# Attention with three banks for row scores and three for single heads' key scores, and the maximum added on TensorE

**Profiler page.** One profiled execution on the slowest core, in us unless ns is written; L12 is line 12 of the kernel. 1 busy time (PEld: TensorE's weight loads), 2 busy tenths in 40 slices (PEclk: granted clock), 3 DMA queues, 4 the chain that ended last, 5 costly groups with the idle time before them and its releaser, 6 DMA issues.

```text
span 676.6 us, 9172 instructions
## 1 busy us (share of the span) xinstructions
PE 584.0 (86%) x3331; PEld 435.7 (64%) x3331; DVE 412.1 (61%) x1004; ACT 301.3 (45%) x431; POOL 172.7 (26%) x184
## 2 busy tenths in 40 slices
PE   2689999999999738999937788999999999998997
PEld 1556565655656325877725575778787878786866
DVE  5677778878878351233215986785568845862340
ACT  3335555455455511344313444562556444752351
POOL 4302222163162362000026854321410041001100
PEclk9779999999999958999978898999999999999999
DMA  5726332154130035484210100000000000000000
GB/s 136 223 98 194 110 111 78 32 162 120 32 92 3 18 122 198 136 248 140 70 36 24 34 20 2 10 22 1 0 16 1 0 1 16 0 1 1 16 1 16
DMA packets 45645, 43.02 MB, mean 64 GB/s; under 512 B 4256, under 2 KB 34976, under 8 KB 45600
## 3 DMA queue, kind: packets, MB, share of 16 engines
q1 hardware_dynamic: 43264, 37.96, 18.7%
q0 software_dynamic: 2048, 4.20, 2.0%
q10 hardware_dynamic: 288, 0.27, 0.2%
HBM read 25.64 MB, written 16.78 MB: 63 GB/s over the span
## 4 chain that ended last, share of the span: by engine, by line
PE 63%; DVE 12%; issue 9%; ACT 6%; POOL 5%; DMA 3%; SPq 1%; DVEq 0%; POOLq 0%; ACTq 0%
PE ps L1844 6%; PE ps L1866 5%; PE ps L1797 5%; PE ps L1569 5%; PE ps L1540 4%; PE ps L1867 4%; PE ps L1947 4%; PE ps L1943 4%; PE ps L1944 4%; PE ps L1788 4%; PE ps L1870 4%; PE ps L1557 3%; DVE pm L977 3%; PE ps L1860 2%; DMA XS<-xs_dram 2%
## 5 line engine op out<-in xcount | busy, mean ns | idle before, releaser
L977 DVE TENSOR_REDUCE pm<-ps 128x4 f32<-128x512 f32 x160 | 104.4, 686 | 26.5 <-PE ps L1543 14.5
L667 ACT ACTIVATE PT<-ps 128x768 f32<-128x768 f32 (+1 forms) x96 | 84.4, 883 | 78.3 <-PE ps L1557 76.8
L535 POOL TENSOR_SCALAR_AFFINE_SELECT PT<-PT 128x512 f32<-128x512 f32 x64 | 40.0, 637 | 148.2 <-ACT PT L667 146.8
L1540 PE MATMUL ps<-KP,QS 128*128 128x512 f32 x160 | 67.6, 452 | 4.1 <-DVE pm L977 2.4
L1557 PE MATMUL ps<-QM,KP 128*128 128x512 f32 (+3 forms) x256 | 60.9, 340 | 0.7 <-DVE QM L991 0.7
L1569 PE MATMUL ps<-PT,V 128*32 128x128 f32 (+3 forms) x512 | 44.6, 442 | 9.7 <-POOL PT L535 9.7
L747 ACT ACTIVATE HT<-ps,cols 128x640 f32<-128x640 f32 x32 | 25.4, 795 | 55.0 <-PE ps L1788 55.0
L1540 PEld LDWEIGHTS ps<-KP,QS 128*128 128x128 f32 x160 | 29.3, 193 | 31.9 <-DVE pm L977 28.8
L1557 PEld LDWEIGHTS ps<-QM,KP 128*128 128x128 f32 x256 | 39.7, 191 | 9.4 <-issue 4.1
L1345 DVE TENSOR_TENSOR_SCAN zero<-decay,OG 128x512 f32<-128x512 f32 x32 | 44.8, 1401 | 1.1
L510 POOL TENSOR_TENSOR rstd<-veps,mhalf 128x4 f32<-128x4 f32 x11 | 12.7, 1158 | 110.2 <-DVE veps L914 110.1
(11 more groups left out here) (279 smaller groups left out, 1306.0 us busy)
## 6 DMA issues: line engine op xcount, KB each, us to landing
qk_dram<-HL SPq DMA_DIRECT2D x24, 256.0 KB
QS<-qk_dram SPq DMA_DIRECT2D x16, 256.0 KB
KP<-qk_dram SPq DMA_DIRECT2D x64, 64.0 KB
W<-in_eW SPq DMA_DIRECT2D x16, 256.0 KB
xs_dram<-zero SPq DMA_DIRECT2D x4, 640.0 KB, 3.4
XS<-xs_dram SPq DMA_DIRECT2D x8, 320.0 KB, 5.0
ys_dram<-zero SPq DMA_DIRECT2D x8, 320.0 KB, 2.9
whole_h_w<-in_h_w SPq DMA_DIRECT2D x2, 1024.0 KB, 9.8
```

Of the source, the lines that this page charges most:

```text
L535: g.affine_select(out=diag, in_=diag, pattern=[[0, 4], [1, P]], compare_op=ALU.is_ge, fill=0.0, base=0, channel_multiplier=-1).then_inc(se ...
L667: act.activation(PT[:, 2 * i:2 * i + 2, a:z], ps[:, 2 * (n % 2) + 2:2 * (n % 2) + 4, 0:z - a], ACT.Exp, scale=float(DK) ** -0.5).then_inc( ...
L977: v.tensor_reduce(pm[:, t, k, :], bank[n % 2].rearrange("p (i n) -> p i n", n=P), AXX, ALU.max).then_inc(pair_free[n % 2], 1)
L1540: mm = pe.matmul(to, QS[:, G % 2, t * P:(t + 1) * P], KP[:, G % 3, k, :, :].rearrange("p i n -> p (i n)"), start=True, stop=t != k)
```

**Old kernel.**

| | before |
|---|---|
| three runs, us | 677.4, 679.67, 679.87 (median 679.67) |
| profiled execution, us | 678.3 |
| its span in the profile, us | 676.6 |
| mean granted TensorE clock | 0.954 |
| TensorE busy (share of the span) | 584.0 us (86%) |
| VectorE busy | 412.1 us (61%) |
| ScalarE busy | 301.3 us (45%) |
| GpSimd busy | 172.7 us (26%) |

**Reference program.**

```python
def _L0_attn_ref(x, WQ, WK, WV, WO):
    Q, K, V = (heads(WQ), heads(WK), heads(WV))          # 16 heads of D_K = 8
    score = jnp.einsum('bhqd,bhkd->bhqk', Q, K) / jnp.sqrt(D_K)
    score = score + mask                                 # -inf above the diagonal
    score = score - jnp.max(score, axis=-1, keepdims=True)
    score = jnp.exp(score)
    score = score / jnp.sum(score, axis=-1, keepdims=True)
    out = jnp.einsum('bhqk,bhkd->bhqd', score, V)
    return out.transpose(0, 2, 1, 3).reshape(B, S, E) @ WO
x = x + _L0_attn_ref(_layernorm(x), WQ, WK, WV, WO)
...
```

**Change tried.** The row scores get a ring of three banks, and the key scores a ring of three banks that each hold one head's unit, so a window has twelve key units and twelve exponentials where it had six. TensorE's order alternates row and key products; the last two key units and the value product of the second key block of window w move into window w+1, and the first two row products of window w+2 into window w. A product of the identity and the queries now adds the queries to the transposed maximum in PSUM, and ScalarE copies the sum out (`take_max`); VectorE's `add_max` is gone. The four multiplications of `normalise` become one.

```diff
-NKU = 2 * NK
+NKU = 4 * NK
+ROWB = 3
+KEYB = 3
...
 def exp_unit(w, n):
-    c, i = n // 2, n % 2
+    c, i = n // 4, n % 4
...
-    act.activation(PT[:, 2 * i:2 * i + 2, a:z], ps[:, 2 * (n % 2) + 2:2 * (n % 2) + 4, 0:z - a], ACT.Exp,
+    act.activation(PT[:, i, a:z], bank[ROWB + n % KEYB][:, 0:z - a], ACT.Exp,
                    scale=float(DK) ** -0.5).then_inc(exp_done, 1)
+def take_max(G):
+    act.wait_ge(tp_full, TURNS["max", G] + 1)
+    act.activation(QM[:, G % 2, :], tp_bank, ACT.Identity).then_inc(tp_free, 1)
...
-def add_max(G):
-    v.wait_ge(tp_full, TURNS["max", G] + 1)
-    v.tensor_tensor(QM[:, G % 2, :], QS[:, G % 2, :].bitcast(F32), tp_bank, ALU.add).then_inc(tp_free, 1)
...
 def one_bank(what, G):
     n = RING[what, G]
-    if n >= 2:
-        pe.wait_ge(pair_free[n % 2], n // 2)
-    return bank[n % 2]
+    if n >= ROWB:
+        pe.wait_ge(row_free[n % ROWB], n // ROWB)
+    return bank[n % ROWB]
...
 def key_scores(w, n):
-    if NKU * w + n >= 2:
-        pe.wait_ge(exp_done, NKU * w + n - 1)
-    for a in range(2):
-        for j in KC[c]:
...
+    if NKU * w + n >= KEYB:
+        pe.wait_ge(exp_done, NKU * w + n - KEYB + 1)
+    for j in KC[c]:
+        at = OFF[j] - OFF[KC[c][0]]
+        mm = pe.matmul(bank[ROWB + n % KEYB][:, at:at + SEQ - j * P], KP[:, w % 3, j, i, :],
+                       QM[:, w % 2, j * P:SEQ], start=True, stop=True)
     mm.then_inc(ts_full, 1)
...
 def turn_max(G):
     claim("max", G)
     pe.wait_ge(mx_done, G + 1)
+    pe.matmul(tp_bank, identr[:, :], QS[:, G % 2, :], start=True, stop=False, skip_group_check=True)
     for t in range(TB):
-        mm = pe.transpose(tp_bank[:, t * P:(t + 1) * P],
-                          MX[:, t, :, :].rearrange("p i c -> p (i c)").bitcast(F32), ident)
+        mm = pe.matmul(tp_bank[:, t * P:(t + 1) * P], MX[:, t, :, :].rearrange("p i c -> p (i c)"),
+                       identr[:, :], start=False, stop=True, skip_group_check=True)
     mm.then_inc(tp_full, 1)
```

More of the change, by code:

```diff
@@ L65, in _turns @@
 def _turns():
-    at = {("max", 0): 0}
+    at = {}
     for w in range(NW):
         before, g = w // NG - 1, w % NG
+        at["max", w] = len(at)
         if before >= 0 and g:
@@ L75, in _turns @@
             at[("turn", None, "logits")[g], before] = len(at)
-        if w + 1 < NW:
-            at["max", w + 1] = len(at)
     return at
@@ L288, in build @@
         rs_full = sem("rs_full")
-        pair_free = [sem(f"pair_free{s}") for s in range(2)]
+        row_free = [sem(f"row_free{s}") for s in range(ROWB)]
         parts, halves = sem("parts"), sem("halves")
@@ L530, in select @@
             def select(w, c):
-                g.wait_ge(exp_done, NKU * w + 2 * c + 2)
+                g.wait_ge(exp_done, NKU * w + 4 * c + 4)
                 for j in KC[c]:
@@ L657, in round_halves @@
                     act.wait_ge(rs_full, n + 1)
-                    act.activation(HL[:, a, 0, :], bank[n % 2], ACT.Identity).then_inc(parts, 1)
+                    act.activation(HL[:, a, 0, :], bank[n % ROWB], ACT.Identity).then_inc(parts, 1)
             def exp_unit(w, n):
-                c, i = n // 2, n % 2
+                c, i = n // 4, n % 4
                 js = KC[c]
@@ L697, in _ @@
                 b, g = w // NG, w % NG
+                take_max(w)
+                if w:
+                    exp_unit(w - 1, 10)
+                    exp_unit(w - 1, 11)
                 exp_unit(w, 0)
@@ L700, in _ @@
                     take_turn("turn2", b - 1, xn2T[:, :])
+                exp_unit(w, 1)
+                exp_unit(w, 2)
+                exp_unit(w, 3)
                 if w:
@@ L704, in _ @@
                     split_v(b)
-                exp_unit(w, 1)
-                exp_unit(w, 2)
-                exp_unit(w, 3)
+                exp_unit(w, 4)
+                exp_unit(w, 5)
+                exp_unit(w, 6)
+                exp_unit(w, 7)
                 if g == 0 and b + 1 < NB:
                     round_halves(b + 1)
+                exp_unit(w, 8)
                 if b and g == 0:
                     take_turn("turn", b - 1, OT[:, :])
[L712 to L717, removed]
+                exp_unit(w, 9)
+            exp_unit(NW - 1, 10)
+            exp_unit(NW - 1, 11)
+            act.wait_ge(pv_done, TB * (NW - 1) + 2)
+            act.wait_ge(tp_full, TURNS["out", NW - 2] + 1)
+            act.activation(OG[:, 0:2 * P], bank[6][:, 0:2 * P], ACT.Identity).then_inc(og_last, 1)
             def take_last(h, n, dst):
@@ L966, in make_halves @@
                     v.wait_ge(parts, 2 * b + a + 1)
-                    v.tensor_tensor(HL[:, a, 1, :], bank[n % 2], HL[:, a, 0, :].bitcast(F32),
+                    v.tensor_tensor(HL[:, a, 1, :], bank[n % ROWB], HL[:, a, 0, :].bitcast(F32),
                                     ALU.subtract).then_inc(halves, 1)
                     v.wait_ge(halves, 2 * b + a + 1)
-                    v.sem_inc(pair_free[n % 2], 1)
+                    v.sem_inc(row_free[n % ROWB], 1)
             def row_max(G, u):
@@ L976, in row_max @@
                 v.wait_ge(rs_full, n + 1)
-                v.tensor_reduce(pm[:, t, k, :], bank[n % 2].rearrange("p (i n) -> p i n", n=P),
-                                AXX, ALU.max).then_inc(pair_free[n % 2], 1)
+                v.tensor_reduce(pm[:, t, k, :], bank[n % ROWB].rearrange("p (i n) -> p i n", n=P),
+                                AXX, ALU.max).then_inc(row_free[n % ROWB], 1)
             def minus_max(G):
-                for m in (8, 9):
-                    v.wait_ge(pair_free[RING[m, G] % 2], RING[m, G] // 2 + 1)
+                for m in (7, 8, 9):
+                    v.wait_ge(row_free[RING[m, G] % ROWB], RING[m, G] // ROWB + 1)
+                if G:
+                    v.wait_ge(tp_full, TURNS["max", G - 1] + 1)
                 link(v.tensor_reduce(mx[:, :, :], pm[:, :, :, :].rearrange("p t k i -> p t i k"), AXX, ALU.max))
@@ L999, in normalise @@
                 link(v.reciprocal(rd, o[:, :, :, DK]))
[L1000 to L1004, removed]
+                v.tensor_tensor(
+                    O[:, :, g * 32:(g + 1) * 32].rearrange("p t (i k) -> p t i k", k=DK), o[:, :, :, 0:DK],
+                    rden[:, :].rearrange("p (t i a) -> p t i a", t=TB, a=1).to_broadcast([P, TB, 4, DK]),
+                    ALU.mult).then_inc(tp_free, 1)
             def tail_of(b):
@@ L1086, in _ @@
             minus_max(0)
-            add_max(0)
             for w in range(NW):
@@ L1095, in _ @@
                     row_max(w + 1, 1)
+                    row_max(w + 1, 2)
                 if b and g == 1:
@@ L1100, in _ @@
                 if rows_next:
-                    row_max(w + 1, 2)
                     row_max(w + 1, 3)
+                    row_max(w + 1, 4)
                 if b and g == 1:
@@ L1105, in _ @@
                 if rows_next:
-                    row_max(w + 1, 4)
                     row_max(w + 1, 5)
+                    row_max(w + 1, 6)
+                    row_max(w + 1, 7)
                 if w:
@@ L1110, in _ @@
                 if rows_next:
-                    for m in range(6, 10):
-                        row_max(w + 1, m)
-                if rows_next:
+                    row_max(w + 1, 8)
+                    row_max(w + 1, 9)
                     minus_max(w + 1)
@@ L1121, in _ @@
                     choose()
+                    spread()
                 if b and g == 3:
                     place()
[L1124 to L1128, removed]
                     count()
@@ L1547, in key_scores @@
             def key_scores(w, n):
-                c, i = n // 2, n % 2
+                c, i = n // 4, n % 4
                 if n == 0:
                     pe.wait_ge(tp_free, TURNS["max", w] + 1)
-                if NKU * w + n >= 2:
-                    pe.wait_ge(exp_done, NKU * w + n - 1)
-                for a in range(2):
-                    for j in KC[c]:
-                        at = OFF[j] - OFF[KC[c][0]]
-                        mm = pe.matmul(ps[:, 2 * (n % 2) + 2 + a, at:at + SEQ - j * P], KP[:, w % 3, j, 2 * i + a, :],
-                                       QM[:, w % 2, j * P:SEQ], start=True, stop=True)
+                if NKU * w + n >= KEYB:
[4 more added lines that the diff above has]
+                                   QM[:, w % 2, j * P:SEQ], start=True, stop=True)
                 mm.then_inc(ts_full, 1)
@@ L1649, in _ @@
             pe.wait_ge(vc0, NB)
-            turn_max(0)
+            row_scores(1, 0)
+            row_scores(1, 1)
             for w in range(NW):
@@ L1653, in _ @@
                 rows_next = w + 1 < NW
+                turn_max(w)
+                if w:
+                    key_scores(w - 1, 10)
                 if rows_next:
-                    row_scores(w + 1, 0)
-                    row_scores(w + 1, 1)
+                    row_scores(w + 1, 2)
+                if w:
+                    key_scores(w - 1, 11)
+                    values(w - 1, 1)
```

(34 more changed lines are left out.)

**Estimate beforehand.** No engine was taken as full; TensorE, the busiest, waited about 2.2 us per window for row banks and masks. Saving about 0.9 us in each of 15 windows, 13.5 us, gave 666 us, range 656 to 677 us.

**Effect.** Run time went down by 1.6%.

The kernel takes 667.84 us (median of four runs, 667.12 to 670.0) where the kernel before takes 679.4 us (four runs, 677.4 to 679.87): a ratio of 0.9841, 95% interval 0.981 to 0.9871. The profiled executions took 668.27 and 678.3 us, with spans of 666.5 and 676.6 us.

The account below looks back on a forecast made before the run.

Parts of the forecast that it names:

- the third bank: Row scores: a third row bank lets TensorE run a row score further ahead, against 20.2 us of waits for row maxima.
- the 2.2 us: Each of some 13.8 windows, 40 to 235 us: TensorE's weight loads wait for row banks and masks, 30.3 us over 155.
- The saving for VectorE: VectorE's loop of about 9 us per window: the change takes off 0.69 us, the query addition.
- 0.9 us in a window, over 15 windows: Attention windows: half to two thirds of 2.2 us of waits go, less TensorE's added product; 13.5 us in all.
- What was thought to hide the gain: Fuller windows: masks and scatters on GpSimd may hide some of the 13.5 us.
- What ScalarE and TensorE pay: Per window: half exponentials of about 0.49 and 0.60 us, 0.6 us to round queries, one TensorE product of about 0.25 us.
- ScalarE's sum for a window: ScalarE per window: 6.4 us of exponentials, 0.6 us rounding and sums near 0.6 us make 7.6 us, below the period.
- The delay of the last key units: Window's edge: delaying the last key units and value product fills TensorE's waits for masks, 10.1 us over 155 us.
- The feared late load: Row scores of the window after next wait for keys loaded late; 0.6 us net lost per window, about 689 us.

**Why the prediction came out, and where its sum did not.**

**The outcome.** The forecast was 666 us within 656 to 677, a gain of 13.5 us; measured were 667.84 us for 679.4, a ratio of 0.9841. That the total came so close is in part luck. The windows of attention, from which the whole forecast was added up, gave 9.01 us in the profiled executions; 2.57 us came before and behind them and 1.47 us were lost in the first expert, and neither was a term of the sum.

**The main cause** is the third bank for row scores, freed by key units of one head, so that TensorE does not wait until VectorE has taken a maximum. With the third row bank alone taken out of the changed kernel, the time is 686.87 us, 1.18% longer than before the change. In the old order of every engine, with the addition moved and the multiplications merged in both, the old banks take 678.17 us and the new ones 671.41 us; the waits of row products' weight loads for row maxima are 18.3 us (60 to 215 us) there with the old banks and 3.1 us (60 to 205 us) with the new. From the first transposes of a maximum to the experts' first product, the profiled executions take 226.42 us before the change, 225.88 us with the old banks and the addition moved, 217.12 us with the new banks too, and 215.13 us with the new order on top. What the third bank and the single-head units are worth apart was not run in the old order; in the new order the units alone, with two row banks, give no gain (the 686.87 us). Through the whole change the waits for row maxima fall from 20.2 us (60 to 215 us) to 6.5 us (60 to 205 us). The Trainium skill, in "Perfetto Trace Analysis", section "Optimization Strategy", says that a gap that keeps coming back on the engine that should be saturated can mean too little SBUF or PSUM for the next tile; the waits of TensorE's weight loads for a row bank agree with that, 38 of up to 1.0 us before the change and 9 after it.

**What bound the kernel.** The prediction said that no engine was full and that TensorE lost about 2.2 us of each window to waits for row banks and masks. In the quiet windows (1 to 3, in which no other batch is finished or projected) no engine was full: TensorE was busy for 10.37 of 11.20 us, and after the change for 10.24 of 10.24. But the 2.2 us were waits of weight loads, which overlap products. (They also come from dividing by quiet windows of 11.2 us; the twelve windows from 62.03 to 209.22 us take 12.27 us on average, which makes it 2.4 us.) TensorE's products themselves waited for 8.0 us in the same 155 us, and mostly for masks; these are the waits of the value products (L1569) and the row products (L1540) before the change:

```profile
PE ps L1569 <- POOL PT L535: 6.5, 11, 0.7
PE ps L1540 <- DVE pm L977: 1.5, 3, 0.7
```

In the quiet window from 73.23 to 84.43 us, nearly all of the idle 0.83 us is one such wait for a mask:

```profile
83.64 0.85 PE L1569 MATMUL ps<-PT,V 128*32 128x384 f32 x8 [0.74 <-POOL PT L535]
```

The window became 0.96 us shorter, and 1.06 us (10.14 us) with the addition left on VectorE, which is more than was idle. So the recorded busy time held lost time too. The likely reason stands in the timeline before: products in close order start about 0.23 us apart though each is recorded with 0.39 us (77.75, 77.99, 78.21 us), and a row product whose weights came late is recorded with 0.50 us (81.19 us). The wait for the mask went with the new order, not with the third bank: in the old order the new banks leave 0.64 us idle in a quiet window of 10.97 us, 0.6 us of it such a wait.

**The saving for VectorE.** The prediction put the removal of 0.69 us from VectorE's loop beside the third bank. By itself it is worth nothing that can be measured: the old kernel with only the addition moved and the normalisation's multiplications merged has a ratio of 0.9981 (0.9958 to 1.0004). With the addition put back on VectorE the changed kernel takes 670.56 us, a ratio of 0.9849 that is not told from the whole change; the merged multiplications were never undone by themselves. Over the whole attention TensorE, not VectorE, was the engine to relieve. The windows in which the experts' ranks are made (7 and 11) are the exception: there VectorE works on the ranks too (busy 10.57 of 12.39 us in window 7 before the change), and moving the addition goes with about 1 us in each, 22.94 us for 24.75 in both with only the addition moved and the multiplications merged, and 21.37 us for 23.36 in the changed kernel, where a row product of window 7 waits 1.15 us for a maximum if VectorE adds. In the quiet windows of the old kernel it costs instead (34.42 us for 33.61 in three).

**The step of the sum that failed** is "0.9 us in a window, over 15 windows", 13.5 us. The 0.9 us is right for the three quiet windows (0.97 us each), and the windows gave 9.01 us in all, unevenly: 1.69 us in each of the two where the experts' ranks are made, 1.72 us in the first, and next to nothing in the others. The 1.72 us are not a removed wait: in the first window the granted clock was 0.77 before and 1.00 after, and a value product had moved out of it. In the two windows with ranks about 1 us of the 1.69 is the moved addition. Two reasons for the poor windows are in the rows. In some of those where the batch before is finished, TensorE was full already (11.27 of 11.27 us in window 6, 12.69 of 12.78 us in window 4); but in window 5 it was idle for 1.56 us before and is for 0.83 us still, which was not followed. And where the next batch is projected, the new order made a wait of its own: the projected queries and keys hold two of the three row banks until ScalarE rounds them, and two exponentials whose key scores are now made behind the projection stand before that rounding; TensorE stands for 0.98 us and window 4 grew from 12.78 to 13.60 us. With the rounding placed two exponentials earlier, window 4 takes 12.81 us, and the windows that begin a batch 38.16 us for 39.94.

**What was thought to hide the gain.** The prediction named GpSimd's masks and scatters. No TensorE wait for a mask is left from 60 to 205 us after the change; what hides it is TensorE's own work and the held row banks.

**What ScalarE and TensorE pay** was sized well: half exponentials forecast at 0.49 and 0.60 us measured 0.493 and 0.597 us, the rounding 0.6 us measured 0.599, and the added product 0.25 us measured 0.23 us from its start to the next. ScalarE's sum for a window, 7.6 us, came out high: it was busy for 6.75 us of a quiet one. The delay of the last key units was credited with covering masks; with it undone alone the kernel takes 671.3 us, 3.5 us more (5.65 us more in the windows), and no wait for a mask comes back: TensorE's weight loads then wait 6.7 us for ScalarE's copy of the queries.

**The feared late load** did not come, in which the first row scores of the window after next would wait for their queries and keys: from 60 to 205 us after the change, no wait of TensorE names a transfer.

**Around the windows** lies the rest. The first transposes of a maximum came 0.29 us sooner, and the stretch from the last ones to the experts' first product took 41.47 us for 43.75, so that this product began 11.58 us sooner (252.67 us for 264.25); but the second expert's began only 10.11 us sooner and the span ended 10.1 us sooner. The missing 1.47 us are lost to TensorE's clock in the first expert.

**What to carry to other kernels.**

When the engine with the most work stands in short, regular waits for another engine to read a bank, take the bank before the work: halving the unit of one ring freed a bank for the other and gave most of the gain, while shortening the reader's loop by 0.69 us gave nothing in the sum. Waits of weight loads are not that engine's idle time; sum such a gain only over the stretches in which its products wait, reading each stretch by itself, and look for whoever else takes banks from the ring (here a projection that held two of three until a late rounding).

**What the runs showed of the hardware that was not expected.**

A stage that ends sooner can cost the next one its clock. Behind the attention TensorE is little busy (3.15 us from 230 to 240 us after the change) and its granted clock falls to 0.50, that is to the lower of its two levels (1.2 of 2.4 GHz); twenty spare products stand ahead of the experts. Before the change the first expert's first sixteen products ran at full clock (1.00 from 264.25 to 268.90 us); this is TensorE's timeline from the spare products on, and behind it the stretch by engine, with the granted clock as the third number from the end:

```profile
253.27 7.39 PE L1806 MATMUL ps<-identr 128*128 128x512 f32 x20 [2.64 <-issue]
262.40 0.77 PE L1779 MATMUL ps<-const,XS 128*128 128x128 f32 x5 [1.75 <-DMA XS<-xs_dram]
264.25 4.65 PE L1788 MATMUL ps<-XST,W 128*128 128x320 f32 x16 [1.08 <-DVE XST L1246]
```

```profile
260.00:265.00 5.00, 2.17 (x11) 1.32 (x11) 0.89 (x2) 0.00 (x0) 0.00 (x0) 1.00 0.89 251
```

After the change the same sixteen products take 6.12 us, at a granted clock of 0.50 in their first 2.33 us (252.67 to 255 us). The same two views, the second with a stretch from before the spare products too:

```profile
241.62 6.59 PE L1829 MATMUL ps<-identr 128*128 128x512 f32 x20 [2.64 <-issue]
250.46 0.77 PE L1802 MATMUL ps<-const,XS 128*128 128x128 f32 x5 [2.25 <-DMA XS<-xs_dram]
252.67 6.12 PE L1811 MATMUL ps<-XST,W 128*128 128x320 f32 x16 [1.44 <-DVE XST L1254]
```

```profile
230.00:240.00 10.00, 3.15 (x25) 2.46 (x24) 6.96 (x45) 2.09 (x4) 6.00 (x7) 0.50 0.21 61
...
250.00:255.00 5.00, 3.10 (x10) 2.08 (x11) 0.89 (x2) 0.00 (x0) 0.00 (x0) 0.73 1.00 326
```

With the rounding moved earlier, which brought the experts' first product another 3.66 us forward (249.01 us), they take 7.31 us, with 0.54 from 250 to 255 us, so 1.19 us of the 3.66 go there. Its timeline and stretch:

```profile
237.88 6.22 PE L1829 MATMUL ps<-identr 128*128 128x512 f32 x20 [2.63 <-issue]
246.81 0.77 PE L1802 MATMUL ps<-const,XS 128*128 128x128 f32 x5 [2.71 <-DMA XS<-xs_dram]
249.01 7.31 PE L1811 MATMUL ps<-XST,W 128*128 128x320 f32 x16 [1.44 <-DVE XST L1254]
```

```profile
250.00:255.00 5.00, 5.00 (x11) 3.15 (x11) 0.00 (x0) 1.59 (x2) 0.00 (x0) 0.54 0.85 319
```

Between the spare products and the experts' first transposes TensorE waited for a transfer 1.75 us before the change, 2.25 us after it and 2.71 us with the early rounding; the spare products were shorter each time (7.39, 6.59 and 6.22 us) and so ended further ahead of the rows. In the traces of the other five kernels the sixteen products take 4.65 us behind waits of 1.08, 1.09, 1.61 and 1.80 us, and 6.26 us behind one of 1.93 us. So the loss does not come from ending sooner as such: with the new banks in the old order the experts' first product came 9.29 us sooner than before the change (254.96 us), behind the wait of 1.09 us, and lost nothing. That the longer wait is what lets the clock fall fits all eight traces, though its length alone does not order the times (6.26 us behind 1.93 us, 6.12 us behind 2.25 us), and no run changed that wait alone. The Trainium skill, in "TensorE: Matmul & The Clock Gate", section "What's actually happening", has the lower clock as the state that idleness brings back and activity lifts; the trace after the change agrees, with 0.50 from 230 to 240 us, 1.00 in the 2.25 us behind the twenty spare products, and 0.50 again when the sixteen begin.
